# All 75 expert tiles written out, their results in a ring of five held buffers

**Trace summary.** One profiled execution on the slowest core, in us unless ns is written; L12 is line 12 of the kernel. 1 busy time (PEld: TensorE's weight loads), 2 busy tenths in 40 slices (PEclk: granted clock), 3 DMA queues, 4 the chain that ended last, 5 costly groups with the idle time before them and its releaser, 6 DMA issues.

```text
span 2104.0 us, 59636 instructions
## 1 busy us (share of the span) xinstructions
PE 1952.9 (93%) x19223; PEld 1474.3 (70%) x19223; DVE 1407.9 (67%) x4535; ACT 1035.9 (49%) x2759; POOL 834.8 (40%) x989
## 2 busy tenths in 40 slices
PE   3999999999999999849959999999999999999998
PEld 1455555555555555338758988988988988889897
DVE  6688888888888888359845555555555555545554
ACT  1777777777777777413323333333333333333332
POOL 3567777777777776320032212112211121211222
PEclk8899999999999999669989999999999999999999
DMA  3556656665565566241054343342251252241251
GB/s 112 152 181 192 194 187 191 196 191 190 187 194 186 189 190 222 88 144 69 17 156 104 92 148 98 94 149 37 34 154 27 39 152 34 34 152 29 37 154 26
DMA packets 218356, 264.35 MB, mean 126 GB/s; under 512 B 58930, under 2 KB 198964, under 8 KB 218164
## 3 DMA queue, kind: packets, MB, share of 16 engines
q1 hardware_dynamic: 192580, 227.07, 33.5%
q0 software_dynamic: 25584, 34.75, 9.3%
HBM read 334.46 MB, written 100.31 MB: 207 GB/s over the span
## 4 chain that ended last, share of the span: by engine, by line
PE 79%; issue 6%; DVE 5%; ACT 5%; DMA 3%; POOL 1%; SPq 1%; ACTq 0%; DVEq 0%; POOLq 0%
PE pair L954 39%; PE o_ps L954 17%; PE ctx_ps L954 9%; PE misc L954 7%; PE self_ps L954 3%; PE misc L967 3%; DMA out<-held,toki_h 1%; ACT p L870 1%; DVE negall L1300 1%; PE ctx_ps L1017 1%; DVE xr L1384 1%; ACT p L875 1%; ACT oT L860 1%; PE pair L982 1%; DVE gall L1352 1%
## 5 line engine op out<-in xcount | busy, mean ns | idle before, releaser
L954 PE MATMUL pair<-eTh,wb 128*128 128x256 f16 (+1 forms) x4800 | 665.3, 263 | 16.8 <-issue 15.4
L941 ACT ACTIVATE sg<-pair 128x256 f32<-128x256 f32 x540 | 206.9, 383 | 699.3 <-PE pair L954 699.3
L1626 DVE TENSOR_TENSOR h<-sg,pair 128x256 f32<-128x256 f32 x540 | 227.4, 421 | 450.5 <-ACT sg L941 448.6
L836 POOL DMA_INDIRECT out<-y,toki x122 | 190.4, 1560 | 804.0 <-DVE y L1550 715.4
L954 PEld LDWEIGHTS pair<-eTh,wb 128*128 128x128 f16 x4800 | 443.1, 99 | 65.8 <-issue 18.8
L1300 DVE TENSOR_REDUCE negall<-pair 128x2 f32<-128x666 f32 x512 | 425.7, 833 | 69.2 <-PE pair L954 60.6
L954 PE MATMUL pair<-eTl,wb 128*128 128x256 f16 (+1 forms) x2400 | 435.3, 263 | 0.0
L870 ACT ACTIVATE p<-self_ps 128x512 f32<-128x512 f32 x512 | 305.1, 596 | 214.5 <-PE self_ps L954 210.4
L954 PE MATMUL ctx_ps<-wb,hh 128*128 128x256 f16 x1088 | 222.9, 273 | 22.6 <-DVE hl L1543 21.1
L954 PEld LDWEIGHTS pair<-eTl,wb 128*128 128x128 f16 x2400 | 226.1, 98 | 23.1
L954 PE MATMUL pair<-kst,qst 48*128 48x333 f16 x1024 | 235.4, 312 | 6.2 <-DMA kst<-k_turn 4.6
(11 more groups left out here) (269 smaller groups left out, 2978.3 us busy)
## 6 DMA issues: line engine op xcount, KB each, us to landing
wb<-wsplit SPq DMA_DIRECT2D x76, 3072.0 KB, 13.6
wsplit<-wout SPq DMA_DIRECT2D x32, 768.0 KB, 3.3
kst<-k_turn SPq DMA_DIRECT2D x128, 126.0 KB, 2.5
xe<-slots SPq DMA_DIRECT2D x60, 260.0 KB, 2.8
qst<-q_turn SPq DMA_DIRECT2D x128, 96.0 KB, 2.1
k_turn<-ks SPq DMA_DIRECT2D x32, 336.0 KB, 2.8
xb<-x SPq DMA_DIRECT2D x32, 256.0 KB
q_turn<-qs SPq DMA_DIRECT2D x32, 256.0 KB, 2.1
```

What stands on the lines that cost most here:

```text
L836: pool.indirect_dma_start(out=out[:], out_offset=bass.IndirectOffsetOnAxis(ap=toki[:, t.k, s:s + 1], axis=0), in_=y[:, t.par, s], in_offse ...
L941: act.activation(sg[:, c % 2], bank[c % 4 // 2][:, c % 2, 0:TS], ACT.Silu, scale=1.0 / WS).then_inc(silu_done, 1)
L954: return pe.matmul(out_, l, r, start=start, stop=stop, **kw)
L1626: dve.tensor_tensor(h32[:, c % 2], sg[:, c % 2], bank[c % 4 // 2][:, c % 2, TS:2 * TS], ALU.mult).then_inc(mult_done, 1)
```

**Timings so far.**

- median of 3 runs: 2108.68 us (2103.11 to 2112.06)
- the profiled execution's own time: 2105.75 us
- its span: 2104.0 us
- PE busy: 1952.9 us (93%)
- DVE busy: 1407.9 us (67%)
- ACT busy: 1035.9 us (49%)
- POOL busy: 834.8 us (40%)
- instructions: 59636
- instruction queues: 117 packets, 1.92 MB and 75 packets, 0.61 MB

**Task.**

```python
probs = softmax(x @ router_gate); topw, topi = top_k(probs, 2)      # 8192 tokens, 8 experts
topw = topw / (topw.sum(-1, keepdims=True) + 1e-09)
gates = zeros((T, E)).at[arange(T)[:, None], topi].set(topw)
top_g, tok_idx = top_k(gates.T, cap)                                # cap = 2560
xe = x[tok_idx]
h = silu(einsum('ech,ehi->eci', xe, gate_w)) * einsum('ech,ehi->eci', xe, up_w)     # H 256, I 1024
ye = einsum('eci,eih->ech', h, down_w) * top_g[..., None]
out = zeros_like(x).at[tok_idx.reshape(-1)].add(ye.reshape(-1, H))
x = x + tanh(g_ffn[0]) * out
```

**Change tried.** The loop goes: all tiles are written out with integer numbers on every engine. The buffers `y` go: tile n from 7 on is scaled into `held[:, n % 5]`. Its evacuation waits for the adds of all tiles up to n - 5, where it waited for those up to n - 2, and the gates of tiles from 12 on wait for the same adds before they overwrite the token numbers `toki[:, n % 5]`.

```diff
-LOOP0, ROUNDS, SEARCH = HOLD + 1, 6, 48
+SEARCH = 48
...
-        y = sb("y", [128, 2, 2, 256])
         held = sb("held", [128, HOLD, 2, 256])
...
-        def tiles(eng, body, chain=None):
-
-            def part(*a):
+        def tiles(body, chain=None):
+
+            for n in range(-1, NT + 1):
                 if chain:
                     chain.rest()
-                body(*a)
-            for n in range(-1, HOLD + 1):
-                part(at(n))
...
-            with eng.Fori(0, ROUNDS) as i:
-                for j in range(10):
...
-                    body(tile_in_loop(i, j))
...
-            for n in range(LOOP0 + 10 * ROUNDS, NT + 1):
-                part(at(n))
+                body(at(n))
...
-            for n in range(1, LOOP0):
-                load_tile(at(n))
-            with sp.Fori(0, ROUNDS) as i:
-                for j in range(10):
-                    load_tile(tile_in_loop(i, j))
-            for n in range(LOOP0 + 10 * ROUNDS, NT):
+            for n in range(1, NT):
                 load_tile(at(n))
...
-                                            in_=y[:, t.par, s], in_offset=None, compute_op=ALU.add).then_inc(s_add, 16)
+                                            in_=held[:, t.k, s], in_offset=None, compute_op=ALU.add).then_inc(s_add, 16)
...
-            add_tile(at(HOLD))
-            with pool.Fori(0, ROUNDS) as i:
-                for j in range(10):
-                    add_tile(tile_in_loop(i, j))
-            for n in range(LOOP0 + 10 * ROUNDS, NT):
+            for n in range(HOLD, NT):
                 add_tile(at(n))
...
             def y_evac(t):
                 dve.wait_ge(y_filled, t.n + 1)
-                if not (isinstance(t.n, int) and t.n < HOLD + 2):
-                    dve.wait_ge(s_add, t.prev().added)
+                dve.wait_ge(s_add, t.shift(-4).added)
                 for s in range(t.blocks):
-                    last = dve.tensor_scalar(y[:, t.par, s], y_ps[t.par][:, s * 256:s * 256 + 256], gf[:, t.par, s:s + 1], None, ALU.mult)
+                    last = dve.tensor_scalar(held[:, t.k, s], y_ps[t.par][:, s * 256:s * 256 + 256], gf[:, t.par, s:s + 1], None, ALU.mult)
                 last.then_inc(y_out, 1)
...
                 if step == 0:
+                    if t.n >= HOLD + 5:
+                        dve.wait_ge(s_add, t.shift(-4).added)
```

More of the change, by code:

```diff
@@ L125, in at @@
     return At(n, n // 2, n % 2, n // 5, n % 5)
-def tile_in_loop(i, j):
-    n = LOOP0 + j
-    return At(10 * i + n, 5 * i + n // 2, n % 2, 2 * i + n // 5, n % 5)
 def due(b, h, slot):
@@ L489, in batches @@
                 part(n)
-        def tiles(eng, body, chain=None):
-            def part(*a):
+        def tiles(body, chain=None):
+            for n in range(-1, NT + 1):
                 if chain:
                     chain.rest()
-                body(*a)
-            for n in range(-1, HOLD + 1):
-                part(at(n))
-            if chain:
-                chain.rest()
-                start = chain.base
-            with eng.Fori(0, ROUNDS) as i:
-                for j in range(10):
-                    if chain:
-                        chain.n = 0
-                        chain.base = start + i * (10 * chain.per) + j * chain.per
-                    body(tile_in_loop(i, j))
[L508 to L511, removed]
-            for n in range(LOOP0 + 10 * ROUNDS, NT + 1):
-                part(at(n))
+                body(at(n))
         block = ctx_stack.enter_context(nc.Block())
@@ L947, in tile @@
                         turned_high(t.next())
-            tiles(act, tile)
+            tiles(tile)
         @block.tensor
@@ L1207, in tile @@
                         turn_tile(t.next())
-            tiles(pe, tile)
+            tiles(tile)
         @block.vector
@@ L1658, in tile @@
                             scale_held(n)
-            link.per = 12
-            tiles(dve, tile, link)
+            tiles(tile, link)
 def kernel(x, ctx_2048, g_xattn, g_ffn, L0_xattn_w_qkv, L0_xattn_w_proj, L0_xattn_b_proj,
```

**Effect.**

| | before | after |
|---|---|---|
| median | 2107.44 us (2103.11 to 2112.06, 4 runs) | 2060.22 us (2057.76 to 2061.68, 4 runs) |
| the profiled execution's own time | 2105.75 us | 2059.11 us |
| its span | 2104.0 us | 2057.2 us |
| instructions executed | 59636 | 57101 |

The account below looks back on a forecast made before the run. TensorE was taken to bound the expert part, so only its own gaps could be gained: 2108.7 - 20.8 (stop) - 2.7 (reduced clock) - 15.4 (gaps at issue) = 2069.8 us. Predicted 2070 us, range 2062 to 2084.

Parts of the forecast that it names:

- The stop: TensorE near 1080 us waits for VectorE's evacuation of tile 7; goes whole, 20.8 us plus 2.7 us of reduced clock.
- The reason given for the stop: At tile 7's evacuation the loop's tile number is no integer, so the first tiles' exemption is not taken; stop 20.8 us.
- The jumps: Five TensorE gaps at "issue", about 150 us apart as the loop's rounds are; all should go, 15.4 us together.
- The way to the other side: Straight code arrives late beside 3 MB weight loads: 1 us gap in each of 67 tiles, about 2137 us; slower: chance 0.03.

**Why it got faster, and why by more than was forecast.**

**The main cause.** TensorE was busy almost all the time in the expert part, and the change took away its two kinds of gaps. About half of the 47.2 us is one stop at the hand-over from the held tiles, the other half five jumps of the loop. By the starts of the tiles in the two traces: 22.9 us between tiles 8 and 10, and 3.1, 4.4, 4.5, 3.4 and 6.6 us, together 22.0, at the tiles 19, 29, 39, 49 and 59; 1.1 us lay ahead of the changed code, and all the rest together moved by 0.6 us.

**The stop: the mechanism and the size were right.** The prediction was that VectorE, evacuating tile 7, waited for the adds of the held tiles 0 to 5 though it wrote to another buffer, and that under the ring it would need only the adds of 0 to 2, which were already in: 20.8 us and 2.7 of reduced clock, 23.5 in sum. 22.9 were measured. The 23.5 came from counting matmuls, 963 in 100 us of full work; in the changed kernel such stretches hold 951 (from 1040 us) and 999 (from 1140 us), so a hit to within 0.6 us was in part luck. With the ring alone put in and the loop kept, the stop was gone and the kernel took 2090.1 us (2108.1 before).

**The reason given for the stop was half of it.** The prediction put it down to the exemption for the first tiles, which is not taken where a tile's number is an expression. With all tiles written out, the exemption taken, but the two buffers and their waits kept, the kernel took 2080.1 us: the stop came two tiles later, at tile 9, with 15.3 us. The adds run one tile after the other, at 6.5 us a tile and more beside a weight load; they start late, near 1057 us, and a wait for adds two tiles old ran into them at tile 7 with the loop and at tile 9 without it. The ring has the patience of five tiles. Its margin at tile 7 is thin: 2 us in the changed kernel, and 2.0 us of waiting where the ring was put in and the loop stayed on all engines but TensorE.

**The jumps: the step that failed is the size of this term.** "Five gaps at issue, 15.4 us together" was taken as the whole cost of the loop's jumps back, while for the long stop the clock behind it was counted. The jumps cost 22.0 us in the same trace. In 1395 to 1399 us, behind the second gap, TensorE did 24 matmuls at a granted clock of 0.60, and 39 in the 4 us after at 1.00; the engine had stood idle for 2.6 us, and the clock was at 0.50, which is 1.2 of 2.4 GHz, when its matmuls came again. Behind the first gap (3.0 us) and the fourth (3.3 us) the clock did not fall, and those steps are 3.1 and 3.4 us. The 6.6 us missing in this term are most of the 8.3 us by which the gain was undersized. With them the sum would have been 2063.2 us, just inside the range; the 3 us from there to 2060.2 are small things in sum: the kernel before had a median of 2107.4 and not 2108.7 us, 1.1 us were gained ahead of the changed code, and the rest is less than single executions differ by.

**That it is the jump, and TensorE's, was tested.** With the loop on TensorE alone the kernel took 2089.6 us, with the loop on all other engines 2065.5, with it nowhere 2060.2. The cost goes with the number of jumps: with twenty tiles in a round and two jumps in place of five, on TensorE alone, it took 2068.6 us, so the 29.3 us of five jumps became 8.4. In the two traces the steps at the jumps sum to 22.6 and 8.1 us. At its own jumps VectorE stood for 3 us too (14.6 us in five), but TensorE runs up to two chunks ahead of it, and lost 1.1 to 1.3 us each.

**What the gap is.** At each of the five gaps of the kernel with the loop on TensorE alone an instruction packet of about 16 KB arrived, where in straight code one comes every 12 us; in the kernel before there is one or more at each gap as well. This fits a fetch of the code at the jump's target. The Trainium skill states this in "Runtime: NRT & Kernel Launch", section Instruction fetch mechanics: prefetch is sequential, and a taken branch to a target outside the window makes the engine wait for a DMA fetch. By that rule long straight code runs without such stalls, and the trace agrees: the changed kernel has no wait at issue in TensorE's matmuls from 990 us on. But the packet stands at the start of each gap, within 0.2 us of the end of the last matmul, and the next matmul comes 2.6 to 3.5 us after that end. What fills the time from the packet to the matmul no trace shows, and the fetch, the branch and what the loop adds around it were not tested apart: that the fetch makes the gap is argued and not shown.

**The way to the other side did not come.** The prediction's strongest danger was that straight code arrives late beside 3 MB weight loads, a gap of 1 us for each of 67 tiles. The changed kernel's TensorE has not one such gap, also where the DMA engines were busy nearly all of the time: from 1078 to 1094 us their mean busy share was about 1, and TensorE was busy for all 16 us. The one wait at issue of straight code is 0.3 us long, in the kernel with all tiles written out and the two buffers kept. Nor was there more code to read: the larger of the two instruction queues brought eight or nine packets in 100 us before and eight after.

**What stays open.** Why the clock falls behind one gap of 3 us and not behind another: it fell behind one of 2.6 us and not behind two of 3.3. In the trace of the ring alone it fell behind all five, and the jumps cost 28.5 us there, 6.5 more than before. With that the parts do not simply add: the ring alone brought 18.0 us by its medians, less than the stop of 22.9 it took away.

**What to carry to other kernels.**

Where TensorE is otherwise never idle, count each backward jump of a loop like this one as 4 to 6 us (single ones cost 2.9 to 7.0 here) and not as the gap that the waits show: look at the granted clock, or at the number of matmuls in the next 4 us, behind every gap. Where buffers are taken back from slow adds, set the wait by how old the adds are when it is reached, and go through the first tiles by hand, since a backlog from the start meets the first wait that reaches into it. To find what a change of structure brought, set the start of one instruction per tile in both traces side by side: the differences stood still for ten tiles at a time and jumped at the causes.

**What the runs showed of the hardware that was not expected.**

- The granted clock fell to 0.50 behind idle gaps of TensorE as short as 2.6 us, in 12 of the 15 jumps of the three traces with a loop of ten on it; the other three gaps, of 3.0, 3.3 and 3.3 us, left it at 1.00. With a loop of twenty a gap of 3.4 us lowered it and one of 2.7 us did not.
- The instruction packet at a jump of TensorE arrived within 0.2 us of the last matmul's end in all ten gaps of two traces (the kernel before, and the loop of ten on TensorE alone), 2.6 to 3.5 us ahead of the next matmul.
- A tile's pair of scatter-adds into memory was done about 3 us after its second half was issued when the DMA engines had room (3.0 us of idle time on GpSimd), and, once or twice at the held tiles of each of the seven traces, 8.2 to 9.7 us after while a 3 MB weight load ran.
